# A chain of six 3x3 convolutions: three far slots of x copied on chip, other ring sizes, lags and load order

**Trace summary.** The page is one execution under the profiler, slowest core; times in us unless marked ns, Lnnn a source line. Parts: engine busy times, 40 slices in busy tenths (PEclk is TensorE's granted clock), DMA queues, the critical chain, the costliest instruction groups (busy, mean ns, idle before and its releaser), DMA issues.

```text
span 544.6 us, 23807 instructions; the slowest of 8 cores (540.7 to 544.6 us)
## 1 busy us (share of the span) xinstructions
PE 526.0 (97%) x10816; PEld 369.4 (68%) x10816; DVE 289.2 (53%) x332; ACT 299.0 (55%) x356; POOL 393.7 (72%) x356
## 2 busy tenths in 40 slices
PE   7988899999999999999999999999999999999994
PEld 2343368788888677777777777777777776777551
DVE  0164756557455465645546564454656446664322
ACT  1464456664565656556565655656565565557461
POOL 0357698997778788777888877788877777785630
PEclk9998999999999999999999999999999999999998
DMA  7994533322333332233333322333411111111233
GB/s 226 259 255 112 161 104 91 116 79 82 92 108 119 99 126 94 74 87 120 118 101 120 97 79 81 120 119 91 125 64 41 42 62 41 41 60 61 63 98 117
DMA packets 16372, 56.41 MB, mean 104 GB/s; under 512 B 2224, under 2 KB 2992, under 8 KB 16272
## 3 DMA queue, kind: packets, MB, share of 16 engines
q1 hardware_dynamic: 15984, 54.69, 32.7%
q10 hardware_dynamic: 288, 0.20, 0.2%
HBM read 36.73 MB, written 18.16 MB: 101 GB/s over the span
## 4 chain that ended last, share of the span: by engine, by line
PE 84%; ACT 1%; POOL 0%; DVE 0%; issue 0%; DVEq 0%; ACTq 0%; POOLq 0%
PE ps L337 79%; PE ps L274 5%; ACT hidden L418 1%; POOL far L368 0%; ACT near L447 0%; ACT far L454 0%; DVE near L538 0%; DVE far L538 0%; DVEq L113 0%; ACTq L113 0%; POOLq L366 0%; POOLq L363 0%
## 5 line engine op out<-in xcount | busy, mean ns | idle before, releaser
L337 PE MATMUL ps<-near,w 64*32 64x512 f32 (+1 forms) x4864 | 496.9, 545 | 0.0
L337 PE MATMUL ps<-far,w 64*32 64x512 f32 (+1 forms) x4864 | 485.0, 545 | 8.3 <-POOL far L368 6.1
L368 POOL COPY far<-near 32x1028 f32<-32x1028 f32 x310 | 358.0, 1155 | 130.3 <-ACT near L447 53.3
L337 PEld LDWEIGHTS ps<-far,w 64*32 64x32 f32 x4864 | 197.0, 106 | 86.0 <-issue 16.0
L337 PEld LDWEIGHTS ps<-near,w 64*32 64x32 f32 x4864 | 211.6, 106 | 61.5 <-issue 12.6
L538 DVE SCALAR_TENSOR_TENSOR near<-ps,small_sb,far 128x512 f32<-128x512 f32 x128 | 94.4, 792 | 146.0 <-PE ps L337 146.0
L447 ACT ACTIVATE near<-ps,small_sb 128x1024 f32<-128x1024 f32 x64 | 71.3, 1114 | 108.2 <-PE ps L337 108.2
L538 DVE SCALAR_TENSOR_TENSOR far<-ps,final_bias,far 128x512 f32<-128x512 f32 x64 | 48.5, 816 | 74.2 <-PE ps L337 74.2
L418 ACT ACTIVATE hidden<-large_sb,small_sb 128x512 f32<-128x512 f32 (+40 forms) x128 | 74.0, 653 | 2.0 <-PE ps L274 2.0
L454 ACT ACTIVATE far<-ps,small_sb 128x1024 f32<-128x1024 f32 x64 | 70.8, 1107 | 0.0
L439 ACT ACTIVATE near<-near 128x1024 f32<-128x1024 f32 x32 | 33.8, 1058 | 52.2 <-DVE near L514 52.2
(11 more groups left out here) (25 smaller groups left out, 25.1 us busy)
## 6 DMA issues: line engine op xcount, KB each, us to landing
near<-x SPq DMA_DIRECT2D x32, 514.0 KB, 5.4
far<-x SPq DMA_DIRECT2D x32, 514.0 KB, 4.3
out<-far SPq DMA_DIRECT2D x32, 514.0 KB, 5.0
far<-kept SPq DMA_DIRECT2D x10, 128.5 KB, 2.5
w<-weights SPq DMA_DIRECT2D x5, 192.0 KB, 10.2
kept<-near SPq DMA_DIRECT2D x14, 64.2 KB, 3.7
large_sb<-large SPq DMA_DIRECT2D x1, 527.0 KB, 9.4
kept<-near SPq DMA_DIRECT2D x3, 128.5 KB, 2.2
```

The costliest lines, as they stand in the source:

```text
L337: mm = pe.matmul(tile, w_sb[c][half(h), i, t, end, :], src[half(h), f // 2, first:first + count], start=start and L < CONVS, stop=stop)
L368: nc.gpsimd.tensor_copy(out=far(L, k)[q, :, :], in_=near(L, k + 1)[q, :, :]).then_inc(next_in[L][k % FAR[L]], 16)
```

**Starting point.**

| what | value |
|---|---|
| time, median of 3 runs (lowest to highest) | 546.85 us (546.42 to 548.37) |
| profiled execution: span of its slowest core, core 0 (no other time of it is recorded) | 544.6 us |
| spans of the 8 cores | 540.7 to 544.6 us |
| TensorE matmuls busy | 526.0 us (97%), 10816 instructions |
| GpSimd busy | 393.7 us (72%) |
| ScalarE busy | 299.0 us (55%) |
| VectorE busy | 289.2 us (53%) |
| GpSimd quadrant copies | 310 of 1155 ns on average |
| mean granted TensorE clock, core 0 | 0.993 of full speed |
| share of the 16 DMA engines, 0 to 20 us and 20 to 40 us | 0.86 and 1.00 |

**Reference program.**

```python
def conv(x, w, b):   # 3x3, stride 1, zero padding 1, NCHW
    return conv_general_dilated(x, w, (1, 1), ((1, 1), (1, 1)), ...) + b
for n in range(3):   # x is (8, 16, 512, 512) float32
    x = x + conv(relu(conv(x, w1[n], b1[n])), w2[n], b2[n])
# then a bias that depends on the distance between row and column:
rel = tril(idx[:, None] - idx[None, :])
pos = maximum(rel.max(-1), abs(L_multiplier * init_L))[:, None]
nd  = log(abs(c * rel) + 1) / (log(abs(c * pos) + 1) + 1e-6)
x   = x + (relu(nd[..., None] * W1 + b1) @ W2 + b2).transpose(2, 0, 1)
```

**Modification.** For the first three steps the far tile of x is no longer loaded. VectorE copies two of its quadrants from near tile k, ScalarE and GpSimd one each from near tile k + 1, before their first jobs. The near ring of level 0 has four slots in place of three, that of level 5 four in place of three; the far ring of level 2 has five in place of six, of level 3 three in place of two, and of level 4 eight in place of five: five more slots in all. LAG and X_LAG change, and with them the order of the jobs. The queue loads near tiles 0 to 3 first, then far tile 3, then the weights of convolution 1, far tile 4 and the weights of convolution 2. With FILLING = 0 the new `hand_on` of ScalarE is never called, and GpSimd completes both quadrants of every later tile, as it did before. The compiler's scratch for dynamic DMA is set to 1024 bytes.

```diff
@@ -43,16 +24,20 @@
 
 SHARED = (2,)
 
+COPIED = 3
+
+FILLING = 0
+
 TURNED = (0, 0, 1, 1, 0, 0, 1)
-NEAR = (3, 3, 2, 3, 3, 3)
-FAR = (5, 3, 6, 2, 5, 3)
+NEAR = (4, 3, 2, 3, 3, 4)
+FAR = (5, 3, 5, 3, 8, 3)
 SUMS = 3
 PAIR_SUMS = 2
 NEAR_SUMS = {2: 3}
 
 
-LAG = (4.0, 3.5, 4.0, 2.0, 4.0)
-X_LAG = 1.0
+LAG = (3.75, 3.5, 4.0, 3.5, 2.5)
+X_LAG = 1.7
 
 
 def order():
@@ -84,6 +69,8 @@
 
 JOBS = order()
 
+TURN = {job: n for n, job in enumerate(JOBS)}
+
 
 SHARED_TURNS = {job: n for n, job in enumerate(job for job in JOBS if job[0] in SHARED)}
 
@@ -230,11 +217,14 @@
                     sp.dma_start(dst[1, :, 0, :], src[low, 1, :]).then_inc(kept_in[L], 16)
                     sp.dma_start(dst[1, :, 1, :], src[low, 0, :]).then_inc(kept_in[L], 16)
 
-            for k in range(3):
+            for k in range(COPIED + 1):
                 load_near(k)
-                load_far(k)
+            load_far(COPIED)
             load_weights(1)
-            load_far(3)
+            for k in range(COPIED + 1, NEAR[0]):
+                load_near(k)
+            load_far(COPIED + 1)
+            load_weights(2)
             sp.wait_ge(padded, 1)
             for c, k in JOBS:
                 L = c + 1
@@ -242,10 +232,10 @@
                     sp.wait_ge(conv_done[0], k + 1)
                     load_near(k + NEAR[0])
 
-                if c == 0 and k == 0:
-                    load_far(4)
-                elif c == 0 and k < 3:
-                    load_weights(k + 1)
+                if c == 0 and COPIED + 2 + k < FAR[0]:
+                    load_far(COPIED + 2 + k)
+                if c == 1 and k < 1:
+                    load_weights(3)
                 elif c == 1 and k == 1:
                     sp.dma_start(large_sb[:, :], large).then_inc(large_in, 16)
                 elif c == 1 and 2 <= k < 4:
@@ -364,7 +354,7 @@
                 if sums_before is not None:
 
                     pool.wait_ge(*sums_before)
-                for q in (quad(TURNED[L]), quad(2 + TURNED[L])):
+                for q in (quad(TURNED[L]), quad(2 + TURNED[L]))[:1 if TURN[L - 1, k + 1] < FILLING else 2]:
                     nc.gpsimd.tensor_copy(out=far(L, k)[q, :, :], in_=near(L, k + 1)[q, :, :]).then_inc(
                         next_in[L][k % FAR[L]], 16)
 
@@ -376,6 +366,12 @@
                 if k >= PAIR_SUMS:
                     pool.wait_ge(conv_done[L], k - PAIR_SUMS + 1)
                 pair_sums(L, far(L, k), far_sums[L][:, k % PAIR_SUMS, :, :]).then_inc(far_sums_made[L], 1)
+
+            def first_far(k):
+
+                pool.wait_ge(x_near_in[k + 1], 16)
+                q = quad(TURNED[0])
+                nc.gpsimd.tensor_copy(out=far(0, k)[q, :, :], in_=near(0, k + 1)[q, :, :]).then_inc(x_far_in[k], 4)
 
             for L in range(CONVS):
                 at = slice(PLANE, WIDTH, PLANE + 1) if L in SHARED else slice(0, WIDTH, WIDTH - 1)
@@ -385,6 +381,8 @@
             last.then_inc(padded, 1)
             pool.wait_ge(padded, 1)
             quads_before = sums_before = None
+            for k in range(COPIED):
+                first_far(k)
             for c, k in JOBS:
                 L = c + 1
                 if L < CONVS and k > 0:
@@ -454,15 +452,32 @@
                     nc.scalar.activation(far(L, k)[:, :, 1:COLS + 1], sums(j), ACT.Relu,
                                          bias=bias_sb[:, c:c + 1]).then_inc(far_made[L], 1)
 
+            def hand_on(L, k):
+
+                act.wait_ge(far_made[L], k + 1)
+                act.wait_ge(near_made[L], k + 2)
+                q = quad(2 + TURNED[L])
+                nc.scalar.activation(far(L, k)[q, :, :], near(L, k + 1)[q, :, :], ACT.Copy).then_inc(next_in[L][k % FAR[L]], 16)
+
+            def first_far(k):
+
+                act.wait_ge(x_near_in[k + 1], 16)
+                q = quad(2 + TURNED[0])
+                nc.scalar.activation(far(0, k)[q, :, :], near(0, k + 1)[q, :, :], ACT.Copy).then_inc(x_far_in[k], 4)
+
             act.dma_start(w_sb[0][:, 0:3, :, :, :], weights[:, 0]).then_inc(weights_in[0], 16)
             act.dma_start(small_sb[:, :], small).then_inc(small_in, 16)
             act.wait_ge(zeros_made, 1)
             nc.scalar.activation(magnitude[:, 3:4], hidden[:, 0, 0:1], ACT.Ln, bias=1.0)
             act.wait_ge(small_in, 16)
             act.wait_ge(padded, 1)
+            for k in range(COPIED):
+                first_far(k)
             for j, (c, k) in enumerate(JOBS):
                 if c % 2 == 0:
                     relu_level(j, c, k)
+                if c + 1 < CONVS and k > 0 and j < FILLING:
+                    hand_on(c + 1, k - 1)
                 if c == 2 and k == 0:
                     prepare()
                 if c == 4 and k == 0:
@@ -557,10 +572,18 @@
                         nc.vector.tensor_tensor(near_sums[L][:, k % NEAR_SUMS[L], :, :], both[:, :, 0, :],
                                                 both[:, :, 1, :], ALU.add).then_inc(near_sums_made[L], 1)
 
+            def first_far(k):
+
+                dve.wait_ge(x_near_in[k], 16)
+                for q in (quad(1 - TURNED[0]), quad(3 - TURNED[0])):
+                    nc.vector.tensor_copy(out=far(0, k)[q, :, :], in_=near(0, k)[q, :, :]).then_inc(x_far_in[k], 4)
+
             nc.vector.memset(hidden[:, 0, :], 0.0).then_inc(zeros_made, 1)
             dve.wait_ge(small_in, 16)
             nc.vector.tensor_tensor(final_bias[:, :], bias_sb[:, 5:6], out_bias, ALU.add).then_inc(final_bias_made, 1)
             dve.wait_ge(padded, 1)
+            for k in range(COPIED):
+                first_far(k)
             dve.wait_ge(final_bias_made, 1)
             for j, (c, k) in enumerate(JOBS):
                 if c % 2:
@@ -653,7 +676,7 @@
     }
     shared = {name: np.ascontiguousarray(v) for name, v in shared.items()}
     in_maps = [{"x": tiled(a["x"][n]), **shared} for n in range(CORES)]
-    nc = bacc.Bacc("TRN2", target_bir_lowering=False, num_devices=1)
+    nc = bacc.Bacc("TRN2", target_bir_lowering=False, num_devices=1, dynamic_dma_scratch_size=1024)
     aps = {name: nc.dram_tensor(name, v.shape, mybir.dt.from_np(v.dtype), kind="ExternalInput").ap()
            for name, v in in_maps[0].items()}
     out = nc.dram_tensor("out", (STEPS, P, 2, WIDTH), F32, kind="ExternalOutput").ap()
```

**Predicted.** TensorE was taken to bound the kernel, leaving only ramp and tail to move: 0.9 - 2.5 - 0.9 - 0.3 = -2.8 us, taken as -2.4 us because some waits return elsewhere. Forecast 544.5 us, range 540.5 to 549 us.

**Outcome.** The kernel now needs 0.54% more time.

The change made the kernel slower by about half a per cent: 551.61 us in the median of six runs after, against 548.52 us in the median of six before, and a ratio of 1.0054 with a 95% interval from 1.0033 to 1.0076. Ratios here leave out executions in which one die ran at a visibly lower clock, so a median and a ratio need not agree exactly.

A forecast was written before the change was run, and what follows sets the result against it.

The forecast's parts named there:

- What bounds the kernel: Whole kernel: TensorE bounds it almost everywhere, busy without a gap from 80 to 400 us; nothing can be won there.
- The start: First convolution: ends about 1.5 us later, less 0.6 us of far-tile waits in the second and third steps; plus 0.9 us.
- The waits on GpSimd in the ramp: Ramp to 80 us: new order and rings remove about half of TensorE's 5.0 us of waits on GpSimd's copies; minus 2.5 us.
- The clock dip: Ramp, 40 to 50 us: about 1.7 us of lost rate, gone in about half of the cases; minus 0.9 us.
- The tail: Last 25 us, with 9.0 us without matmuls: minus 0.3 us allowed for the different lags.
- The rival that was named: Ramp: copied quadrants asked for too early, two or three stalls of about 2 us, near 551 us; slower by over 0.5%: 0.15.

**Why the prediction was wrong.**

The prediction was 544.5 us, a gain of 2.4 us, and the kernel became slower by 0.54%, about 3 us. Below, a step is the work of one convolution on one thirty-second of the image, and the means are those of the eight cores of one profiled execution.

**The main cause** is the late first far tile. VectorE's and ScalarE's copies were placed behind a wait for small constants, which landed only at 10.97 us on the slowest core, and TensorE lost its full clock while it waited. The third step of the first convolution ended 3.7 us later than before. Moving these copies ahead of that wait, with nothing else altered, took the ratio to the kernel before from 1.0054 to 0.9999 (0.9978 to 1.0021).

**What bounds the kernel** was read rightly: from 80 to 400 us TensorE was without matmuls for 0.7 us on the slowest core after and for none before. The loss was made in the ramp, and the tail gave a part of it back.

**The start, forecast at +0.9 us, measured +3.7 us.** This is the term that was mis-sized and turned the sign. The mechanism had been named (VectorE gets its constants at 10.55 us), with a first step ending 1.5 us later. It ended 6.0 us later, at 18.0 in place of 12.0 us. Of that, 4.2 us are the later first far matmul (13.3 in place of 9.1 us). On the slowest core the constants came at 10.97 us, the one-column addition after them took 0.99 in place of 0.16 us, and the two quadrant copies ended just ahead of the matmul at 14.19 us, 2.1 us after their start in place of the 1.4 us assumed. The forecast had also taken the latest core of before, at 10.38 us, where the mean was 9.1 us. The other 1.8 us are the clock: from first far matmul to first activation it took 4.7 us after, 2.9 us before. The forecast allowed for no fall of the clock there. Of the 6.0 us, 2.3 us came back by the third step, since the second and third no longer waited for far tiles; 0.6 us had been forecast for it.

**The clock's share was tested.** Keeping TensorE busy through the wait, with 10 rounds of warming matmuls in place of 4, left the copies behind the constants and took the ratio to 1.0020 (1.0003 to 1.0038). So the fall of the clock, with the wait it lengthens, was worth about 1.9 us. The two repairs were not tried together, and their gains need not add.

**The waits on GpSimd in the ramp, forecast at -2.5 us, did not change.** From 30 to 80 us TensorE waited 5.7 us for completed quadrants before and 5.7 us after. The step failed because it gave the new order and rings a gain that they do not have there. The copies alone would have shortened these waits: with the old order and rings and the copies as late as in the kernel after, TensorE was without matmuls for 4.1 us from 30 to 80 us, against 5.9 before and 6.0 after. The wait ahead of the first step of the third convolution, 1.1 to 2.2 us before, then shrank to 0.2 us or none. With the new order it was 2.0 to 2.2 us on every core. In their first 24 jobs the two orders differ in one swap: the new one puts the fourth step of the first convolution ahead of the second step of the second. That this swap brings the wait back is not shown, since the rings changed with it.

**The clock dip, forecast to be gone in half of the cases (-0.9 us), stayed.** It had been read on one core, from 40 to 50 us; other cores have it from 30 to 40 us. From 30 to 50 us the granted clock averaged 0.93 before and 0.92 after, and from 50 to 80 us it was 1.00 and 0.99, so the ramp behind 24 us lost 0.4 us more to the clock. From 30 to 40 us it was 1.00 on all cores in both runs with copied tiles and the old order, where the wait of 2 us was missing.

**The tail, allowed -0.3 us without a reason, gave -1.9 us.** Behind 500 us TensorE was without matmuls for 8.8 us before and 6.9 us after. In all five executions profiled with the new order and rings the mean was 6.7 to 6.9 us, in the three with the old ones 8.5 to 8.8 us. About 1.1 us of it is a wait for GpSimd near 510 us, which every core of the kernel before had and none after.

Added up, +3.7, +0.1 (time without matmuls from 30 to 80 us), +0.4 and -1.9 us make 2.3 us; the spans of the profiled executions grew by 3.1 us in the mean. The rest was not traced in full.

**The rival that was named** expected two or three new stalls of about 2 us from the new order, on top of the late start, and 551 us. Against the kernel before none was added. Against the same copies with the old order one was, the 2 us wait above, and the tail gave 1.7 us back. That the median after was 551.6 us is chance: in the same runs the kernel before took 548.5 us, not the 546.85 us from which 551 had been counted.

**The new order and rings together** earned nothing that can be measured: with the copies made early, the old ones gave 0.9986 (0.9968 to 1.0005) and the new ones 0.9999 (0.9978 to 1.0021).

**What the copies did give** shows when they are taken away. With the new order and the far tiles loaded, a move issued at 15.2 us landed at 29.9 us and held ScalarE up, and the ratio was 1.0090; with that move first and the weights of convolution 2 behind it, these weights held VectorE up for 6.5 us, and it was 1.0080. With the copies, three tiles of 514 KB need no transfer, and the corresponding move, issued at 21.0 us, landed after 5.6 us. Whether the new order with loaded tiles could break even under a better queue order stays open.

**What to carry to other kernels.**

When on-chip work replaces a transfer at the start of a kernel, place it by its own inputs: look up every wait that stands ahead of it in that engine's program, since a tiny transfer behind large ones can land as late as they do. Ask what the clock will do before sizing a delay of TensorE's first work: here a gap of 4.4 us was followed by nearly 4 us of matmuls at half the clock. Before taking a transfer out or putting it back, ask which later small transfer shares the queue with it: here, with the far tiles loaded and the new order, each of two queue orders made another one late. And read a new order of jobs stretch by stretch and on all cores: two ratios within 0.13% of each other hid a gain of 1.8 us in the tail and a loss of about 2.7 us in the ramp (1.2 us without matmuls and 1.5 us of clock).

**What the runs showed of the hardware.**

VectorE and GpSimd held each other up. A quadrant copy of 32 x 1028 numbers on VectorE took 0.68 to 0.69 us alone and 1.42 us beside a GpSimd copy. The spread of the six in the kernel after, then one of the long ones and the GpSimd copy that it met:

```profile
L579 DVE COPY far<-near x6: 684/692/1422, 12.0 to 17.1; 32x1028 f32<-32x1028 f32 x6
...
12.71 1.42 DVE L579 COPY far<-near 32x1028 f32<-32x1028 f32 x1
...
12.44 1.14 POOL L374 COPY far<-near 32x1028 f32<-32x1028 f32 x1 [0.49 <-DMA near<-x]
```

The Trainium skill, SBUF — State Buffer, "Who interferes with whom", says that the two share a port pair taken as an exclusive lock for a whole instruction. The traces agree: the addition of two one-column inputs started with GpSimd's copy and ended with it, 0.99 us in place of 0.16 us.

A copy over 32 partitions was no cheaper than one over 128 (0.69 against 0.70 us), so splitting a tile by quadrants saved VectorE nothing.

A transfer of 6 KB, issued at 1.17 us on ScalarE's queue beside tiles of 514 KB on the other queue, landed 9.8 us later on core 7 of the kernel after.
